# The input of the expert layer prepared inside the attention loop, and the last group's output divided and projected in two halves

## What was changed

The separate stage `expert_input` goes. Six of the eight chunks (batches 0 to 2) are normalised, turned, scaled and summed in the loop's last cycles: their statistics at cycle CYCLES - 11 on DVE, the root at CYCLES - 6 on POOL, the layernorm from CYCLES - 5 on DVE, and one chunk a cycle is turned on PE, scaled and summed on DVE from CYCLES - 3 to CYCLES + 2. Scale and shift of these six are applied by DVE and not by ACT. The last batch's two chunks follow behind its output, then the batch norm's columns, in the same block. The last quad's output is turned and divided in halves: the first half at CYCLES - 4, while the loop still runs, and its chunk is turned, projected and added at CYCLES - 3, - 2 and 0; the second half comes after the loop. `h3_t` is allocated ahead of the attention and holds the tables `trig` and `both` until they are no longer read; the normalised chunks go into work buffers of the attention and the linear layer.

```diff
@@ -311,6 +311,14 @@
 O_TURN, O_MUL, O_ADD = 0, 1, 2
 LAST = CYCLES + 10
 
+FIRST_OUT = CYCLES - 4
+LAST_OUT = ((CYCLES - 3, CYCLES - 2, CYCLES), (CYCLES + OUT_CYCLE + 1, CYCLES + OUT_CYCLE + 2, CYCLES + OUT_CYCLE + 3))
+H_READY = CHUNKS * (B - 1)
+H_STATS, H_ROOT, H_NORM = CYCLES - 11, CYCLES - 6, CYCLES - 5
+H_TURN = {CYCLES - 3 + c: c for c in range(H_READY)}
+H_LAST = CYCLES + 6
+H_TURN[H_LAST], H_TURN[H_LAST + 1] = H_READY, H_READY + 1
+
 
...
         for u in range(CHUNKS):
-            step = cycle - base - OUT_STEP * u
-            if 0 <= step <= O_ADD:
-                yield b, u, step
+            for step in (O_TURN, O_MUL, O_ADD):
+                if cycle == (base + OUT_STEP * u + step if b + 1 < B else LAST_OUT[u][step]):
+                    yield b, u, step
 
 
 def ring_jobs(cycle):
@@ -408,13 +416,17 @@
...
         ht = sb("p_ht", [P, CH])
-        both = [sb(f"p_both{w}", [P, 2, CH]) for w in range(2)]
+        h3_t = k.h3_t
+        both = [h3_t[:, 2 * T + 2 * CH * w:2 * T + 2 * CH * (w + 1)].rearrange("p (i x) -> p i x", i=2)
+                for w in range(2)]
         parts = [sb(f"p_parts{w}", [P, PARTS, CH], BF16) for w in range(2)]
-        trig = sb("p_trig", [P, 2, T])
+        trig = h3_t[:, 0:2 * T].rearrange("p (i x) -> p i x", i=2)
 
         val = sb("l_val", [P, R, C])
         even = sb("l_even", [P, R, C])
@@ -575,6 +571,10 @@
         shift = sb("l_shift", [P, B * TB])
         turned = sb("l_turned", [P, CH])
         update = sb("l_update", [P, R, C])
+        h_in = [xn, val, even, odd, rnd, rnd_odd, xn, val]
+        bn = (max_parts[:, :, :, :].rearrange("p b a m -> p (b a m)").bitcast(F32)
+              .rearrange("p (n s) -> p n s", s=6))
+        mv, work = scale[:, 0, 0:2], inv[:, 0, 0:3]
...
+                def h_root(first, last, count):
+                    at = slice(R * first, R * last)
+                    pool.wait_ge(h_var, count)
+                    nc.gpsimd.tensor_tensor(k.rstd[:, at], k.tmp[:, 0, at], k.half[:, at], ALU.pow).then_inc(h_rstd, 1)
+
                 for cycle in range(FIRST, LAST):
                     quad, c = cycle // NU, cycle % NU
+                    if cycle == H_ROOT:
+                        h_root(0, H_READY, 1)
...
+                    if cycle == H_LAST:
+                        for c in range(H_READY, NCH):
+                            h_root(c, c + 1, c - H_READY + 2)
+                pool.wait_ge(bn_var, 1)
+                nc.gpsimd.tensor_tensor(work[:, 1:2], work[:, 0:1], k.half[:, 0:1], ALU.pow).then_inc(bn_root, 1)
...
+                def divide_half(job, u):
+                    quad = QUADS - 1
+                    s, g = quad // NG, quad % NG
+                    view = ring(job, u).rearrange("p (n h c) -> p n h c", h=QH, c=32)
+                    over = recip[:, quad % 2, tiles(u), :]
+                    dve.wait_ge(ring_full, job + 1)
+                    nc.vector.reciprocal(over, view[:, :, :, DH]).then_inc(rcp, 1)
+                    dve.wait_ge(rcp, quad + u + 1)
+                    dst = Y[s % 2][:, tiles(u), g * QH * DH:(g + 1) * QH * DH]
+                    nc.vector.tensor_tensor(dst.rearrange("p n (h c) -> p n h c", c=DH), view[:, :, :, 0:DH],
+                                            bcast(over, 3, DH), ALU.mult).then_inc(ring_dve, 1)
+
+                def h_stats(first, last, count):
+                    at = slice(R * first, R * last)
+                    dve.wait_ge(y_added, last)
+                    link(tile_stats(nc, k, range(R * first, R * last)))
+                    tile_moments(nc, k, link, at, h_var)
+
+                def h_normalise(c, count):
+                    dve.wait_ge(h_rstd, count)
+                    normalise(nc, dve, k, h_in[c], R * c).then_inc(h_norm, 1)
+
+                def h_take(c):
+                    job = JOB["h", c]
+                    scale_c, bias_c = h_gates(c)
+                    dve.wait_ge(ring_full, job + 1)
+                    nc.vector.tensor_scalar(h3_t[:, h_cols(c)], ring(job, 0), scale_c, bias_c,
+                                            ALU.mult, ALU.add).then_inc(ring_dve, 1)
+
+                def h_sums(c):
+                    if c < H_READY:
+                        dve.wait_ge(ring_dve, read_count("h", c))
+                    else:
+                        dve.wait_ge(ring_act, read_count("h_last", c))
+                    return nc.vector.bn_stats(bn[:, c, :], h3_t[:, h_cols(c)])
+
+                def h_affine():
+                    affine = k.affine
+                    link(nc.vector.bn_aggr(mv[:, :], bn[:, :, :]))
+                    nc.vector.tensor_scalar(work[:, 0:1], mv[:, 1:2], EPS, None, ALU.add).then_inc(bn_var, 1)
+                    dve.wait_ge(bn_root, 1)
+                    link(nc.vector.tensor_tensor(affine[:, 0:1], work[:, 1:2], k.bn_w[:, 0:1], ALU.mult))
+                    link(nc.vector.tensor_tensor(work[:, 2:3], mv[:, 0:1], affine[:, 0:1], ALU.mult))
+                    nc.vector.tensor_tensor(affine[:, 1:2], k.bn_w[:, 1:2], work[:, 2:3], ALU.subtract)
...
+                    if quad == QUADS - 1:
+                        divide_half(job, 1)
+                        return
...
+                    if cycle == H_STATS:
+                        h_stats(0, H_READY, 1)
+                    if cycle == H_NORM:
+                        dve.wait_ge(lo_ready, 2 * CHUNKS * PHASES)
+                    if H_NORM <= cycle < H_NORM + H_READY // 2:
+                        for c in range(2 * (cycle - H_NORM), 2 * (cycle - H_NORM) + 2):
+                            h_normalise(c, 1)
+                    if cycle == CYCLES + OUT_CYCLE:
+                        h_stats(H_READY, H_READY + 1, 2)
+                    if cycle in H_TURN and cycle < H_LAST:
+                        h_take(H_TURN[cycle])
+                        h_sums(H_TURN[cycle])
+                h_stats(H_READY + 1, NCH, 3)
+                for c in range(H_READY, NCH):
+                    h_normalise(c, c - H_READY + 2)
+                for c in range(H_READY, NCH):
+                    ins = h_sums(c)
+                link(ins)
+                h_affine()
...
+                def h_take(c):
+                    job = JOB["h_last", c]
+                    scale_c, bias_c = h_gates(c)
+                    act.wait_ge(ring_full, job + 1)
+                    nc.scalar.activation(h3_t[:, h_cols(c)], ring(job, 0), ACT.Identity, bias=bias_c,
+                                         scale=scale_c).then_inc(ring_act, 1)
...
-                    for n in range(TB):
+                    for n in range(R if quad == QUADS - 1 else 0, TB):
                         last = nc.tensor.transpose(ring(job, n // R)[:, n % R * P:(n % R + 1) * P],
...
+                def turn_first():
+                    quad = QUADS - 1
+                    job = JOB["out_first", quad]
+                    pe.wait_ge(out_ready, 2 * quad + 1)
+                    free(job)
+                    for n in range(R):
+                        last = nc.tensor.transpose(ring(job, 0)[:, n * P:(n + 1) * P], out_sb[:, n * P:(n + 1) * P],
+                                                   k.ident[:, :])
+                    last.then_inc(ring_full, 1)
+
+                def turn_h(c):
+                    job = JOB["h" if c < H_READY else "h_last", c]
+                    pe.wait_ge(h_norm, c + 1)
+                    free(job)
+                    for j in range(R):
+                        last = nc.tensor.transpose(ring(job, 0)[:, j * P:(j + 1) * P], h_in[c][:, j, :], k.ident[:, :])
                     last.then_inc(ring_full, 1)
 
                 def scores(n):
...
                 def turn_y(b, u):
                     job = JOB["y_turn", b, u]
-                    pe.wait_ge(ring_dve, read_count("out", NG * (B + b + 1) - 1))
+                    quad = NG * (B + b + 1) - 1
+                    pe.wait_ge(ring_dve, read_count("out_first" if quad == QUADS - 1 and u == 0 else "out", quad))
...
+                    if cycle == FIRST_OUT:
+                        turn_first()
+                    if cycle in H_TURN:
+                        turn_h(H_TURN[cycle])
...
-def expert_input(nc, k, h3_t, affine):
...
 PAIRS = [(0, 1, 8), (1, 2, 4), (2, 4, 2), (4, 8, 1)]
@@ -2135,14 +2167,13 @@
     with ExitStack() as ctx:
         k = Layout()
         setup(nc, ctx, d, k)
+        k.h3_t = ctx.enter_context(nc.sbuf_tensor("h3_t", [P, TOK], F32))
+        k.affine = k.tmp[:, 1, 0:2]
         with ExitStack() as attention_ctx:
             setup_attention(nc, attention_ctx, k)
             weights(nc, d, k)
             blocks(nc, d, k)
-        h3_t = ctx.enter_context(nc.sbuf_tensor("h3_t", [P, TOK], F32))
-        affine = ctx.enter_context(nc.sbuf_tensor("affine", [P, 2], F32))
-        expert_input(nc, k, h3_t, affine)
-        experts(nc, d, k, h3_t, affine)
```

(33 more changed lines are left out.)

## What the kernel has to compute

```python
    h = _layernorm(x, axis=-1) * (1 + ca) + sa
    x = x + ga * _L1_attn_ref(h, ...)            # softmax attention, then out @ wo.T
    h = _layernorm(x, axis=-1) * (1 + cb) + sb
    x = x + gb * _L1_ffn_ref(h, ...)
def _L1_ffn_ref(inputs, gamma, beta, w_q, keys, key_in, key_out):
    x = inputs.reshape(b * n, d)
    mu = jnp.mean(x, axis=0)
    var = jnp.mean(jnp.square(x - mu), axis=0)
    xn = (x - mu) * jax.lax.rsqrt(var + BN_EPS) * gamma + beta
    q = (xn @ w_q.T)...                          # top-k of product keys, expert sums
```

## Where the time went without the edit

| what | value |
|---|---|
| time, median of 3 | 1705.43 us (1704.3 to 1706.83) |
| profiled execution, own time | 1704.83 us |
| its span | 1703.1 us |
| busy over the span | PE 79%, DVE 75%, ACT 54%, POOL 30% |
| 1185 to 1205 us (last cycles of the loop) | PE busy 16.96, ACT 15.74, POOL 4.97, DVE 0.78 us of 20; granted clock 1.00 |
| 1205 to 1215 us | PE busy 6.22, ACT 4.24, POOL 2.40, DVE 0.78 us of 10; granted clock 1.00 |
| 1215 to 1245 us (end of the output, then `expert_input`) | DVE busy 23.78, PE 9.98, POOL 9.50, ACT 6.92 us of 30; granted clock 0.57 |
| 1245 to 1703 us (`experts`) | DVE busy 405.59, PE 307.44, ACT 129.82 us of 458; granted clock 0.71 |

### One profiled run, no edit

One profiled execution on the slowest core, in us unless ns is written; L12 is line 12 of the kernel. 1 busy time (PEld: TensorE's weight loads), 2 busy tenths in 40 slices (PEclk: granted clock), 3 DMA queues, 4 the chain that ended last, 5 costly groups with the idle time before them and its releaser, 6 DMA issues. The chain is left out here.

```text
span 1703.1 us, 45926 instructions
## 1 busy us (share of the span) xinstructions
PE 1351.7 (79%) x18566; PEld 664.1 (39%) x18566; DVE 1282.8 (75%) x4121; ACT 918.1 (54%) x1694; POOL 515.7 (30%) x956
## 2 busy tenths in 40 slices
PE   5568998888888888988888989998544776677775
PEld 3323333233333333333333333333223656555665
DVE  1277786886887788687777777784389999999981
ACT  2127677667756766675676677767441322333320
POOL 3314234444543454444343243223200000000010
PEclk9559999999989999998999999999876766777766
DMA  6433113112300221221023122100000000000000
GB/s 155 135 116 112 64 52 112 58 38 84 106 30 29 85 94 48 72 96 32 29 88 104 37 85 86 57 30 1 1 1 2 3 10 10 10 10 10 4 10 16
DMA packets 76448, 90.21 MB, mean 53 GB/s; under 512 B 9149, under 2 KB 56582, under 8 KB 75790
## 3 DMA queue, kind: packets, MB, share of 16 engines
q1 hardware_dynamic: 71770, 84.86, 15.7%
q10 hardware_dynamic: 4468, 2.43, 0.5%
HBM read 46.62 MB, written 39.86 MB: 51 GB/s over the span
## 5 line engine op out<-in xcount | busy, mean ns | idle before, releaser
L1120 ACT ACTIVATE probs<-psum 128x512 f32<-128x512 f32 x1152 | 622.0, 596 | 286.0 <-PE psum L1370 283.2
L957 DVE TENSOR_REDUCE neg_two<-psum 128x2 f32<-128x1024 f32 (+3 forms) x480 | 495.6, 1078 | 165.2 <-PE psum L1327 164.5
L1370 PE MATMUL psum<-qop,kop 112*128 112x512 bf16 (+7 forms) x1536 | 358.9, 334 | 12.9 <-ACT probs L1120 12.5
L880 POOL TENSOR_SCALAR_AFFINE_SELECT probs<-probs 128x256 f32<-128x256 f32 (+1 forms) x640 | 230.9, 367 | 380.7 <-ACT probs L1120 367.3
L1390 PE MATMUL psum<-probs,vop 128*32 128x512 f32 (+3 forms) x3072 | 316.1, 507 | 4.1 <-ACT out_sb L1127 3.5
L957 DVE TENSOR_REDUCE neg_max<-psum 128x2 f32<-128x768 f32 (+3 forms) x224 | 194.1, 915 | 104.0 <-PE psum L1327 103.4
L1327 PE MATMUL psum<-kop,qop 48*128 48x512 bf16 (+3 forms) x1536 | 183.9, 340 | 40.2 <-DVE Y L999 17.6
L2091 PE MATMUL psum<-x_wts,x_hot_a 64*64 64x16 f16 x8192 | 112.9, 193 | 118.2 <-issue 98.2
L1370 PEld LDWEIGHTS psum<-qop,kop 112*128 112x128 bf16 (+1 forms) x1536 | 108.6, 98 | 240.6 <-ACT probs L1120 161.8
L1315 PE MATMUL psum<-mask_a,ident 128*128 128x128 bf16 x1024 | 107.9, 227 | 82.8 <-DVE neg_two L957 42.5
L2091 PEld LDWEIGHTS psum<-x_wts,x_hot_a 64*64 64x64 f16 x8192 | 106.5, 143 | 127.4 <-issue 105.8
(11 more groups left out here) (224 smaller groups left out, 1608.4 us busy)
## 6 DMA issues: line engine op xcount, KB each, us to landing
q_products<-p_parts SPq DMA_DIRECT2D x28, 384.0 KB, 3.2
k_products<-p_parts SPq DMA_DIRECT2D x28, 384.0 KB, 3.7
qop<-q_products SPq DMA_DIRECT2D x64, 144.0 KB
kop<-k_products SPq DMA_DIRECT2D x62, 144.0 KB
qop<-q_products SPq DMA_DIRECT2D x64, 96.0 KB
kop<-k_products SPq DMA_DIRECT2D x62, 96.0 KB
q_products<-p_parts SPq DMA_DIRECT2D x14, 256.0 KB, 3.4
k_products<-p_parts SPq DMA_DIRECT2D x14, 256.0 KB, 3.7
```

What stands on the lines that cost most here:

```text
L880: nc.gpsimd.affine_select(out=block_of, in_=block_of, compare_op=ALU.is_ge, fill=0.0, base=0, pattern=[[0, block_of.shape[1]], [1, P]], ch ...
L957: ins = nc.vector.tensor_reduce(dst, ring_pair(job)[:, :, at:at + len(pairs) * w] .rearrange("p b (i k) -> p b i k", k=w), AX.X, ALU.max, ...
L1120: nc.scalar.activation(probs[:, n % PBUF, :], score[n % SCORES], ACT.Exp, scale=float(DH) ** -0.5).then_inc(exped, 1)
L1370: last = nc.tensor.matmul(score[n % SCORES][:, at:at + wide], kop[quad % OPS][rows, place(h), key * P:(key + 1) * P], qop[quad % OPS][rows ...
```

## On the chip

The edit saved 0.78% of the run time.

The changed kernel takes 1690.66 us (median, 1689.0 to 1694.93) against 1706.13 us (1704.3 to 1707.53) of the kernel before, measured together: a ratio of 0.9922 with a 95% interval of 0.9899 to 0.9944. The profiled execution took 1689.0 us, its span is 1687.3 us, 15.8 us under the 1703.1 of before.

The account below looks back on a forecast made before the run. It took the loop's end as held by PE and ACT together (2.4 us a cycle), then a serial chain of 36.3 us. 18.8 us off the chain less 5.2 of loop growth gives 13.6: 1692 us, range 1686 to 1698.

Parts of the forecast that it names:

- The chain from the last output's copy to the experts: Serial chain behind the loop, up to the experts' first instruction: from 36.3 us to some 17.5, giving back 18.8.
- The rest of the output: After the last copy: second half's turn, division, projection and add, about 6.5 us, from the old 9.5 less one chunk's pass.
- What follows: Behind the output: two chunks of layernorm, turn, scaling and sums, the batch norm's columns and block's end, about 11 us.
- a root of 1.1 us: In the last two chunks' layernorm: a root of about 1.1 us (1.65 for eight columns), counted on the chain.
- the sums of both chunks: Near the chain's end, after the last two chunks' scaling: sums of 1.4 us, counted on the chain.
- The batch norm's columns and the block's end: End of the chain ahead of the experts: 2.1 us for the columns and 0.6 for the block's end.
- The loop grows by 5.2 us: Attention loop's last cycles: 4.2 us of added PE jobs and perhaps 1 us of stalls, set against the 18.8 gained.
- seven jobs of 0.6: PE before its last probabilities: half turn, first chunk's turn and projection, four turned chunks, about 0.6 us each, 4.2 us.
- 1 us of stalls: In the loop's last cycles: PE waits for DVE's chunks, perhaps 1 us.
- The experts stay as they are: The experts behind the attention: no change in their time.
- The strongest way to end slower: Late chunks and root stall ACT's exponentials 18 us or more, or experts' clock drops (about 1711 us); slower 0.03.
- 3 us saved for 1.8 us: Last output in halves: 3 us saved behind the loop for 3 x 0.6 us of PE jobs in it.

## Review

### Why the prediction was right

The main cause of the measured outcome is that the expert input's work on six of eight chunks left the serial chain behind the last residual add and ran beside the attention loop and the last projection, in time in which DVE had been idle. The stretch behind the last add fell from 26.85 to 8.88 us. With this part of the change alone, the last output divided and projected whole, the kernel ran at 0.9899 of the kernel before (0.9868 to 0.9929), the whole change at 0.9922 (0.9899 to 0.9944). With the same instructions, but all of them kept behind the last add, it took 1715.39 us against 1707.41 of the kernel before.

The prediction said 1692 us and a gain of 13.6; measured are 1690.66 us and a gain of about 15.5. The mechanism is as predicted: the work leaves the serial chain and the loop grows by less. That the number is so close owes something to luck, since three terms were off by about 2 us each and not all in one direction: one part of the chain was 1.7 us longer than put, the other 2.1 us shorter, and the loop grew by 2.0 us less. Step by step:

- *The chain from the last output's copy to the experts becomes 17.5 us, from 36.3.* It became 17.12. But its two terms missed in opposite ways. The rest of the output, put at 6.5 us, took 8.24. The estimate was of the halves by themselves (in the kernel before with the halves alone it takes 6.46 us) and left out that the turned chunks share DVE and the ring of banks with them. For 1.06 us the last projection waits until DVE, after the seventh chunk's statistics, scales the sixth chunk (with these two jobs swapped the stretch is 7.18). Nearly all of the 0.7 us between 7.18 and 6.46 lie ahead of the last division: it begins 2.02 us behind the output's copy and not 1.34, because DVE first scales and sums the fifth chunk. What follows, put at 11 us, took 8.88. The sum put a root of 1.1 us and the sums of both chunks, 1.4, on the chain. But the eighth chunk's root of 1.04 us ran under the seventh's layernorm of 1.11, and the seventh's sums ran while PE and ACT worked on the eighth, so that only 0.69 us of the 1.4 count. The batch norm's columns and the block's end, put at 2.7 us, took 2.1.
- *The loop grows by 5.2 us: seven jobs of 0.6 on a PE without slack, and 1 us of stalls.* It grew by 3.24. That PE has no slack in most of these cycles is right: turning the first three chunks twice lengthened their cycles by 0.43 to 0.44 us each. The size was too large. A turned chunk in a cycle of its own costs 0.48 us and not the 0.66 of its row, whose end overlaps with what follows. The fourth chunk cost nothing, because PE turns it in what had been a wait of 0.65 us for POOL's masks. And there were no stalls: in the loop PE waited 1.0 us for exponentials, as before (1.1), and never for a chunk. The prices don't simply add, either. The halves alone lengthen the loop by 2.42 us and the turned chunks alone by 1.45, but both together by 3.24 and not 3.87. With the halves alone PE waited 0.52 us for exponentials in the two cycles with the first half's turn and projection; with a turned chunk beside them it waited 0.25, so a chunk cost only 0.17 us there.
- *The experts stay as they are.* 457.96 us before, 457.21 after, at a granted clock of 0.71 in both.
- *The strongest way to end slower: late chunks stall the ring.* Not seen. The root for the six early chunks (24 columns) ended at 1197.39 and the first chunk was normalised by 1198.67, three microseconds before PE turned it at 1201.60. The root was late, as DVE had been idle for 6.20 us until it ended, but in the loop DVE has that time.

What the sum did not say is that the other part of the change is worth almost nothing; it had it at 3 us saved for 1.8 us. Dividing and projecting the last output in halves takes 3.00 us from behind the loop and adds 2.42 us to it. Alone it gave 1.0009 of the time before (0.9991 to 1.0027). Beside the dissolved input it adds only 1.79 us to the loop, but what it saves shrinks too: together the stretches from the first half's copy to the experts only go from 34.19 us with the last output whole to 34.04. With the sixth chunk scaled ahead of the seventh's statistics they are 32.97 us.

The Trainium skill, on the page "Perfetto Trace Analysis" (Optimization Strategies), advises to keep the matmul engine busy and, when it idles because others aren't done, to optimize the engines that block the critical path. The windows of this case agree for the separate stage: PE was busy there for 8.82 of 26.85 us and DVE for 23.78.

### What to carry to other kernels

A serial stage between two pipelined ones is worth dissolving when most of its inputs are ready early and the engine that holds it idles in the loop ahead; price each moved job at the engine that is full in the loop (0.48 us a turned chunk here), and look for waits in which a job is free or cheap (0 us in a wait for masks, 0.17 beside a wait for exponentials). Moving work off a chain into a loop whose engine has no slack gains only the difference: the halves by themselves gave 3.00 us and cost 2.42. Jobs that share a ring of banks want their readers in the order in which the writers wait: one statistics job put ahead of a bank's reader cost 1.06 us at the end of the chain.

### What the runs showed of the hardware

GpSimd's power of 24 columns took 4.18 us, of 8 columns 1.65, of 4 columns 1.02 and of one 0.55, close to 0.4 us and 0.16 for each column. As it grows with the columns, one root for six chunks delays the first of them. In the changed kernel DVE sat idle for 6.20 us until it ended, which cost nothing, as the first chunk was still ready about three microseconds before PE turned it. With all the work behind the last add the same root held the chain up: DVE waited 4.37 us for it.

Four float32 transposes of 128x128 took 0.66 us on PE at a granted clock of 1.00 (2.4 GHz) and 1.11 us in the stretch at 0.50 (1.2 GHz), after PE had been idle for 4.85 us. The Trainium skill, "TensorE: Matmul & The Clock Gate" (Part 4: PE-mode transpose), states for a bf16 transpose of 128x128 about 390 ns in isolation and about 275 ns in one kernel, and that the full clock does not engage for transposes. The transposes here are float32. Placed between the loop's matmuls they ran at a granted clock of 1.00, with a median of 272 ns each; behind the loop, at 0.50, one took up to 477 ns. So here the clock's level shows in their time. Whether transposes alone would raise the clock no run shows.

The last projection, eight float32 matmuls of 128x128, took 1.13 us at a granted clock of 1.00 in the changed kernel, 1.57 at 0.68 with all the expert input's work behind the last add, and 2.05 at 0.50 with four chunks turned twice. In the last of these the clock had fallen ahead of the projection, and the stretch from the last output's copy to the last add was longer for it by 0.9 us (9.14 and not 8.24).
